# Graph layer with experts: the first seven mix tiles overlapped in three PSUM banks, and nine step iterations per expert block

**Profile.** How to read it: one execution, slowest core, us unless ns; L and a number is a source line. 1 busy time by engine, 2 the same in 40 slices (tenths; PEclk the granted TensorE clock), 3 DMA queues, 4 the chain that set the end, 5 groups by cost and what they waited for, 6 DMA issues and landing times.

```text
span 3260.6 us, 58539 instructions
## 1 busy us (share of the span) xinstructions
PE 2912.4 (89%) x17948; PEld 2575.1 (79%) x17948; DVE 2242.5 (69%) x5979; ACT 994.0 (30%) x1689; POOL 1953.7 (60%) x2003
## 2 busy tenths in 40 slices
PE   0799995667799999999999999999999999999988
PEld 0688884566688788888888888888888888878878
DVE  7576766566766767777776777777777777676723
ACT  2333330001133323333333333333332333333244
POOL 2566665777766666666665666666666666666500
PEclk9999997788899999999999999999999999999999
DMA  9899997778888887888878888788887888888844
GB/s 259 283 325 321 321 321 208 220 225 249 250 274 269 280 259 248 284 256 272 275 246 269 258 271 279 243 285 250 284 267 248 282 255 274 265 273 276 254 146 139
DMA packets 638057, 852.63 MB, mean 261 GB/s; under 512 B 63579, under 2 KB 515497, under 8 KB 637607
## 3 DMA queue, kind: packets, MB, share of 16 engines
q1 hardware_dynamic: 495087, 536.50, 50.6%
q0 software_dynamic: 95776, 262.27, 27.3%
q10 hardware_dynamic: 46872, 50.02, 4.5%
HBM read 542.52 MB, written 314.58 MB: 263 GB/s over the span
## 4 chain that ended last, share of the span: by engine, by line
PE 57%; DMA 15%; issue 11%; DVE 8%; POOL 4%; SPq 2%; ACT 1%; ACTq 1%; DVEq 0%; POOLq 0%; PEld 0%; PEldq 0%
PE PS L1869 55%; DMA steps<-normed_nodes,steps 12%; POOL steps L794 4%; DVE steps L1450 3%; DMA feed<-in_L_ffn_W_dram 1%; DVE h_low L1104 1%; DMA step_sums<-steps 1%; SPq L575 1%; PE PS L1939 1%; DVE feed L1104 1%; DMA feed<-step_sums 1%; DVE steps L1404 1%; DMA steps<-in_dst_dram 0%; DVE steps L1382 0%; SPq L545 0%
## 5 line engine op out<-in xcount | busy, mean ns | idle before, releaser
L794 POOL DMA_INDIRECT steps<-normed_nodes,steps x1968 | 1935.0, 983 | 1075.0 <-PE PS L1869 634.6
L1450 DVE SCALAR_TENSOR_TENSOR steps<-steps,PS 128x256 f32<-128x256 f32 x1968 | 942.2, 479 | 679.3 <-PE PS L1869 638.6
L1869 PE MATMUL PS<-steps 128*128 128x128 f32 x7872 | 1175.4, 287 | 215.9 <-DMA steps<-normed_nodes,steps 132.9
L1869 PEld LDWEIGHTS PS<-steps 128*128 128x128 f32 x7872 | 1081.4, 199 | 306.9 <-DMA steps<-normed_nodes,steps 131.5
L1869 PE MATMUL PS<-bases_s,feed 128*128 128x256 f32 x1568 | 370.3, 380 | 1.2 <-issue 1.2
L994 ACT ACTIVATE feed<-PS,bnc 128x512 f32<-128x512 f32 (+1 forms) x416 | 307.3, 751 | 172.2 <-PE PS L1869 168.3
L1404 DVE TENSOR_TENSOR steps<-steps 128x512 f32<-128x512 f32 x495 | 330.5, 688 | 4.3
L1869 PEld LDWEIGHTS PS<-bases_s,feed 128*128 128x128 f32 x1568 | 287.7, 191 | 35.9 <-issue 1.4
L1869 PE MATMUL PS<-w_one,feed 128*128 128x256 f32 (+1 forms) x980 | 286.5, 424 | 2.2 <-issue 2.2
L993 ACT ACTIVATE h_high<-PS,bnc 128x512 fp32r<-128x512 f32 (+1 forms) x208 | 156.5, 752 | 414.9 <-PE PS L1869 414.9
L1001 ACT COPY feed<-feed 128x1024 f32<-128x1024 f32 x98 | 206.3, 2105 | 225.5 <-DMA feed<-step_sums 207.8
(11 more groups left out here) (229 smaller groups left out, 2831.1 us busy)
## 6 DMA issues: line engine op xcount, KB each, us to landing
step_sums<-steps SPq DMA_DIRECT2D x492, 512.0 KB
split_in<-expert_split SPq DMA_DIRECT2D x104, 1024.0 KB, 8.3
feed<-step_sums SPq DMA_DIRECT2D x392, 128.0 KB
steps<-step_types SPq DMA_DIRECT2D x126, 256.0 KB
steps<-normed_nodes,steps POOLq DMA_INDIRECT x1968
w_zero<-in_L_ffn_Wo_dram SPq DMA_DIRECT2D x52, 256.0 KB
w_one<-in_L_ffn_Wo_dram SPq DMA_DIRECT2D x52, 256.0 KB
mixbuf<-mix_hidden SPq DMA_DIRECT2D x50, 256.0 KB
```

The costliest lines, as they stand in the source:

```text
L794: pool.indirect_dma_start(out=ring[:, k, :], out_offset=None, in_=xnD, in_offset=bass.IndirectOffsetOnAxis(ap=idxc[:, u, k:k + 1], axis=0) ...
L1450: dve.scalar_tensor_tensor(acc[:, k % ACCR, :], acc[:, (k - 1) % ACCR, :], keepc[:, k:k + 1], PS[:, a:a + C], ALU.mult, ALU.add).then_inc( ...
L1869: return pe.matmul(o, a, b, start=start, stop=stop)
```

**Old kernel.**

- median of 3 runs: 3264.34 us (3253.14 to 3267.98)
- span of the profiled execution: 3260.6 us, 58539 instructions
- TensorE busy: 2912.4 us, 89%
- VectorE busy: 2242.5 us, 69%
- ScalarE busy: 994.0 us, 30%
- GpSimd busy: 1953.7 us, 60%
- DMA: 852.63 MB, mean 261 GB/s

**Task.**

```python
def _L0_gnn_ref(h, src, dst, rel_type, norm, bases, w_comp):
    weight = jnp.einsum('rb,bio->rio', w_comp, bases)
    xw = jnp.einsum('ni,rio->nro', h, weight)
    msg = xw[src, rel_type] * norm
    return jax.nn.relu(jax.ops.segment_sum(msg, dst, num_segments=h.shape[0]))

def _L0_mix_ref(x, ...):
    Q, K = jax.nn.elu(q) + 1.0, jax.nn.elu(k) + 1.0        # q, k, v = x @ Wq, x @ Wk, x @ Wv, 8 heads
    KV = jnp.einsum('nshd,nshv->nhdv', K, v)
    Z = 1.0 / (jnp.einsum('nlhd,nhd->nlh', Q, K.sum(axis=1)) + ATT_EPS)
    msg = jnp.einsum('nlhd,nhdv,nlh->nlhv', Q, KV, Z) * L
    msg = _layernorm(msg.reshape(N, L, C) @ Wm, g1, b1)
    h = jax.nn.relu(jnp.concatenate([x, msg], axis=-1) @ W1) @ W2
    return x + _layernorm(h, g2, b2)

def _L0_ffn_ref(x, ...):                                   # 8 experts
    w = jax.nn.softmax(jnp.mean(x, axis=0) @ Wr + br, axis=-1)
    h = jax.nn.relu(_bn(jnp.einsum('bfd,edh->bfeh', x, W1) + b1, ...))
    h = jax.nn.relu(_bn(jnp.einsum('bfeh,ehk->bfek', h, W2) + b2, ...))
    return jnp.einsum('bfed,fe->bfd', jnp.einsum('bfeh,ehd->bfed', h, Wo) + bo, w)

xn = _layernorm(x)
x = x + gnn(xn, ...) + mix(xn, ...)
x = x + ffn(_layernorm(x), ...)
```

**Modification.** The four iterations with steps alone and the six with three mix tiles are gone. Block 0 now has 7 iterations (FORE) and mixes tiles 0 to 6 in them, a tile every 14 steps, so that up to three are under way, each in one of the PSUM banks 3, 4 and 5 in turn; its three combinations stand in its iterations 2, 3 and 4, and its rows are turned in iteration 5. Each later block has 9 iterations for 8, so that an expert starts every 18 steps for 16 and a mix tile every 36 for 32. The number of iterations is 123 as before (17 + 7 + 11 x 9 for 17 + 10 + 12 x 8). Later tiles of a block load their step sums in block iterations 1, 2 and 4, for 1, 2 and 4 of COMB before, now with a wait for the sums kept up to that iteration. The diff, cut to its core:

```diff
-BLK = 8
+BLK = 9
 SPAN = BLK * UN
 EXP_AT = SPAN // EXPERTS
 MIX_AT = SPAN // SUP
-COMB, TURN = (1, 2, 4, 5), (3, 6)
-PLAIN = 4
-M2_AT = M1_ITS + PLAIN
-FIRST = M2_AT + 2 * SIZES[0]
-ITERS = FIRST + (BLOCKS - 1) * BLK
+FORE_AT = M1_ITS
+FORE = 7
+FORE_TILES = AT[2]
+FORE_BANKS = 3
+def fore_at(n):
+    return 14 * n - 4
+BLOCK_ONE = FORE_AT + FORE
+ITERS = BLOCK_ONE + (BLOCKS - 2) * BLK
+def comb(b):
+    return (1, 2, 4, 5)[:SIZES[b]] if b else (2, 3, 4)
+def turns(b):
+    return tuple(t for t in ((3, (0, 1)), (6, tuple(range(2, SIZES[b])))) if t[1]) if b else ((5, (0, 1, 2)),)
+def its(b):
+    return BLK if b else FORE
+def mix_tiles(b):
+    if b == 0:
+        return [(n, fore_at(n)) for n in range(FORE_TILES)]
+    return [(AT[b + 1] + j, MIX_AT * j) for j in range(SIZES[b + 1])] if b + 1 < BLOCKS else []
+LOAD_IT = (0, 1, 2, 4)
...
+        def mix_bank(n, a=0, b=512):
+            return bank(B_MIX + (n % FORE_BANKS if n < FORE_TILES else 0), a, b)
...
@@ tensor @@
-            for it in range(M1_ITS, M2_AT):
-                for k in range(UN):
-                    step(it, k)
-                    if k == 3:
-                        coef_mm(it + 1)
             def mix_msg(n):
                 pe.wait_ge(sem("query_in"), 16 * (n + 1))
-                pe.wait_ge(sem("m2_mo"), LEAD + n)
+                pe.wait_ge(sem("m2_mo"), LEAD + (n if n >= FORE_TILES else max(n - FORE_BANKS + 1, 0)))
                 for h in range(KH):
-                    last = mm(bank(B_MIX, h * (P + 4), (h + 1) * (P + 4)), qt[:, h, :], kvb[:, h, :])
+                    last = mm(mix_bank(n, h * (P + 4), (h + 1) * (P + 4)), qt[:, h, :], kvb[:, h, :])
...
-            for n in range(SIZES[0]):
-                for half in range(2):
-                    it = M2_AT + 2 * n + half
-                    for k in range(UN):
-                        step(it, k)
-                        if k == 3:
-                            coef_mm(it + 1)
-                        mixing(n, half * UN + k, MIX)
...
-                    if b + 1 < BLOCKS and j < SIZES[b + 1]:
-                        mixing(AT[b + 1] + j, m, MIX)
-            block_its(FIRST, 0, None, True)
-            for b in range(1, BLOCKS - 1):
-                block_its(FIRST + BLK * b, b, b - 1, True)
-            block_its(None, BLOCKS - 1, BLOCKS - 2, True)
+                    for n, begun in mix_tiles(b):
+                        mixing(n, at_step - begun)
+            for b in range(BLOCKS - 1):
+                block_its(block_at(b), b, b - 1 if b else None)
+            block_its(None, BLOCKS - 1, BLOCKS - 2)
```

More of the change, by code:

```diff
@@ L76, with turn_steps, block_at, groups_before @@
 M1_BUFS = 3
-PLAIN = 4
-M2_AT = M1_ITS + PLAIN
-FIRST = M2_AT + 2 * SIZES[0]
-ITERS = FIRST + (BLOCKS - 1) * BLK
+FORE_AT = M1_ITS
[10 more added lines that the diff above has]
+    return tuple(t for t in ((3, (0, 1)), (6, tuple(range(2, SIZES[b])))) if t[1]) if b else ((5, (0, 1, 2)),)
+def turn_steps(b):
+    return {UN * i + (12 if len(js) < 3 else 10) + 2 * n: j for i, js in turns(b) for n, j in enumerate(js)}
+def its(b):
+    return BLK if b else FORE
+def block_at(b):
+    return BLOCK_ONE + BLK * (b - 1) if b else FORE_AT
+def groups_before(b):
+    return sum(len(turns(c)) for c in range(b))
+def mix_tiles(b):
+    if b == 0:
+        return [(n, fore_at(n)) for n in range(FORE_TILES)]
+    return [(AT[b + 1] + j, MIX_AT * j) for j in range(SIZES[b + 1])] if b + 1 < BLOCKS else []
 SETS = 4
@@ L620, in m1_it, with fore_its @@
                             load_m1(t + M1_BUFS)
-            def mix_it(it, n, half, tile, nxt):
-                for k in range(UN):
+            def fore_its(tiles):
+                for step in range(FORE * UN):
+                    i, k = divmod(step, UN)
+                    it = FORE_AT + i
                     if k % BATCH == BATCH - 1:
@@ L628, in mix_it @@
                         next_types(it)
[L629 to L634, removed]
+                    for n, begun in mix_tiles(0):
+                        m = step - begun
+                        if m == 9:
+                            load_query(n + 1, tiles[n + 1])
+                        if m == 30:
+                            load_shift(n, tiles[n])
+                        if m == 31:
+                            load_hidden(n + 1, tiles[n + 1])
+                    if step == 6:
+                        sp.wait_ge(sem("grow_in"), 48)
+                        sp.dma_start(last_row[:, :], lastD.rearrange("s a -> a s")).then_inc(sem("grow_in"), 16)
+                    if i == 1 and k == 4:
+                        sp.wait_ge(sem("grow_in"), 64)
+                        kept(it)
+                        load_agg(0, 0, tiles[0])
+                    if i in comb(0)[:-1] and k == 7:
+                        load_agg(0, comb(0).index(i) + 1, tiles[comb(0).index(i) + 1])
+                    if step == 100:
+                        load_layers(0, 0)
+                    if step == 104:
+                        load_third(0, 0)
+                    if step == 108:
+                        load_layers(0, 1)
             def block_its(it0, b, tiles, fed, prep):
@@ L657, in block_its @@
                         load_agg(b, 0, tiles[0])
[L658 to L673, removed]
+                    if prep and i in LOAD_IT[1:size(b)] and k == 7:
+                        if it0 is not None:
+                            kept(it0 + i)
+                        load_agg(b, LOAD_IT.index(i), tiles[LOAD_IT.index(i)])
+                    for e in range(EXPERTS):
+                        if step == EXP_AT * e + 12 and (prep or e < EXPERTS - 2):
+                            load_layers(EXPERTS * fed + e + 1, (e + 2) % EXPERTS)
+                        if step == EXP_AT * e + 4 and (prep or e < EXPERTS - 1):
+                            load_third(EXPERTS * at(fed) + size(fed) * e, (e + 1) % EXPERTS)
             sp.wait_ge(sem("grow_in"), 32)
@@ L1037, in expert_weights, with mixing @@
                 act.copy(wt[:, 0:SIZES[fed] * P], bank(B_O, 0, SIZES[fed] * P)[0:EXPERTS, :]).then_inc(sem("r_wt"), 1)
+            def mixing(n, m):
+                if m == 8:
+                    mix_turned_msg(n)
+                if m == 16:
+                    root(n, "msg", 0)
+                if m == 17:
+                    mix_normed(n)
+                if m == 19:
+                    mix_turned(n)
+                if m == 31:
+                    mix_hidden(n)
+                if m == 33 and n < FORE_TILES - 1:
+                    root(n, "base", 1)
             def block_its(b, fed, prep):
-                for step in range(SPAN):
+                cs = comb(b) if prep else ()
+                for step in range(its(b) * UN):
                     i, k = divmod(step, UN)
-                    j, m = divmod(step, MIX_AT)
-                    n = AT[b + 1] + j
-                    mixed = b + 1 < BLOCKS and j < SIZES[b + 1]
                     if fed is not None:
@@ L1079, in block_its @@
-                    if prep and i in TURN and k in (13, 15) and 2 * TURN.index(i) + k // 15 < SIZES[b]:
-                        row_turned(b, 2 * TURN.index(i) + k // 15)
-                    if prep and i == BLK - 1 and k == 1:
+                    if b > 0 and step % MIX_AT == 1 and (step == 1 or b + 1 < BLOCKS and step // MIX_AT < SIZES[b + 1]):
+                        root((AT[b + 1] if b + 1 < BLOCKS else TILES) + step // MIX_AT - 1, "base", 1)
+                    for n, begun in mix_tiles(b):
+                        mixing(n, step - begun)
@@ new lines, in block_its @@
+                    if i + 1 in cs and k == 14:
+                        agg_order(b, cs.index(i + 1), 0)
+                    if i in cs and k == 4:
+                        agg_order(b, cs.index(i), 1)
+                    for g, (at_it, js) in enumerate(turns(b)):
+                        if prep and i == at_it and k == 4:
+                            act.wait_ge(sem("b_var"), groups_before(b) + g + 1)
+                            act.activation(bnr[:, 1, js[0]:js[-1] + 1], bnr[:, 0, js[0]:js[-1] + 1], ACT.Sqrt
+                                           ).then_inc(sem("b_root"), 1)
@@ L1082, in block_its @@
+                    if prep and step - 1 in turn_steps(b):
+                        row_turned(b, turn_steps(b)[step - 1])
+                    if prep and i == its(b) - 1 and k == 1:
                         rows_high(b)
-                    if prep and i == BLK - 1 and k == 12:
+                    if prep and i == its(b) - 1 and k == 12:
                         act.wait_ge(sem("r_sub"), b + 1)
@@ L1556, in _, with num, moments @@
                     last_steps()
[L1557 to L1561, removed]
             mlink = Chain(dve, "mix_chain")
[L1565 to L1570, removed]
+            def num(n):
+                return mix_bank(n, 0, 2 * (P + 4)).rearrange("p (k n) -> p k n", k=KH)
+            def moments(n, which):
```

(95 more changed lines are left out.)

176 lines of the change are left out of this document (59 added, 117 removed).

**Forecast.** The prediction took TensorE to bound the blocks with experts, while the 18 iterations before them waited mainly for gathered rows. It summed 3264 - 232 (front) + 132 (eleven added block iterations) = 3164 us, range 3125 to 3210 us.

**Effect.** Change in run time: +1.0%.

The changed kernel takes 3300.77 us (median of 4 runs, 3292.09 to 3307.76) where the kernel before, timed beside it, takes 3266.16 us: ratio 1.0101, 95% interval 1.0077 to 1.0124. The forecast was 3164 us.

What follows compares the result with a forecast made beforehand.

Steps and rivals of the forecast that it cites:

- The step that failed: Eleven iterations moved into eleven blocks, one each, would cost 12 us apiece, +132 us in all.
- small waits for gathered rows: Blocks with experts: only 36 us of waits in ten blocks were for gathers, so little idle time would be added.
- the term that failed: Idle time in each added block iteration: some, within the 12 us taken beside 9.2 us of step products and 0.6 us of coefficients.
- the sign that was forecast: Whole kernel: faster, with a chance of 0.92 that it would be by over 0.5%.
- TensorE's work for the added iteration: Blocks with experts: each added iteration costs TensorE 9.2 us in step products and 0.6 us in coefficients.
- the packed front holds: Block 0: seven iterations carry seven mix tiles and three combinations in 163 us, three banks letting successive tiles' chains overlap.
- The slow alternative that was named: Blocks keep 25 us per iteration, +275 us, packed stretch 200 us through mix chain waits: 3344 us; slower had chance 0.04.
- The front's saving: Between projections and first block with experts: 395 us for 18 iterations removed, 163 us for seven kept, -232 us.
- A free third of TensorE in the front: The 18 iterations before the first block with experts leave TensorE idle a third of the time, waiting mainly for gathered rows.

**Why the prediction was wrong: the ninth iteration of a block cost 22 us, not 12.**

**The step that failed.** The prediction moved eleven iterations from a region where TensorE idles a third of the time into eleven blocks that TensorE bounds, at 12 us each: 9.9 us of its own work and 2 us of idle time. It took the small waits for gathered rows in the blocks, 36 us in ten, for slack, and gave no price to waits for VectorE. Measured, a block grew from 199.2 to 220.6 us, by 21.4 us, of which 11.5 were TensorE's work and 9.9 idle time, and the eleven blocks took 244 us more, not 132. So the term that failed is the idle time, 9.9 us for 2.

**The main cause: in a block of nine iterations TensorE waits longer on two suppliers at once, the gathered rows and VectorE's running sum.** In ten blocks its waits for rows rose from 36 to 64 us and those for the running sum from 11 to 50 us. Relieving them one after the other, in both kernels, gives the price of each:

| | block of 8 | block of 9 | added | of it TensorE's work, idle |
|---|---|---|---|---|
| forecast | 199.2 | 211.2 | 12 | 9.9, 2 |
| as measured | 199.2 | 220.6 | 21.4 | 11.5, 9.9 |
| gathers up to 16 steps ahead | 195.4 | 213.5 | 18.1 | 10.1, 8.0 |
| and VectorE's selection work mostly left out | 193.0 | 208.2 | 15.2 | 9.5, 5.7 |

Of the 9.4 us a block by which the forecast was short, 3.3 went with the longer lead and 2.9 more with the lighter VectorE; 3.2 us stay.

**The lead of the gathers.** The program lets gathers run eight steps ahead of TensorE, and since it waits for the rows of two steps at once, six steps stand between the release of a gather and its use: 9.2 us at the 1.53 us a step of the changed blocks. From release to landing a gather took 7.3 us (median), but 9.9 us at the 90th percentile, part of it because GpSimd issues only one per 1.25 us. So most rows are in time, and the late ones hold TensorE up. With gathers up to 16 steps ahead the changed kernel took 3196 us for 3301, its waits for rows in ten blocks were gone, and a block took 213.5 us. But the kernel before gained almost as much by the same edit, 3192 us for 3266: by the profiles some 42 us in its eleven blocks and 25 us in its thin iterations. So the lead explains why each kernel was slow, and only a third of the error in the ninth iteration.

**VectorE's work per step.** VectorE adds each step's product to the running sum and TensorE has four slots for those products, so where few other products stand between steps it waits for VectorE: with the long lead 62 us in ten blocks against 19 with eight iterations. With 18 us a block of VectorE's work on the selection matrices left out (155.3 to 137.7 us busy), those waits fell from 62 to 19 us and the changed kernel took 3140 us for 3168 of the kernel before treated alike: 28 us gained, the sign that was forecast and little over a quarter of the 100 us.

**What stays open.** With both relieved the ninth iteration still brings 5.7 us of idle time (8.9 for 3.2 a block); 1.5 of them is the wait for a turned row's copy on ScalarE, and moving that turn only moved the wait. Whether the rest is the order of waits on engines that work in order was not tested. Nor is it shown how much of the two reliefs overlaps: with the short lead the lighter VectorE brought 30 us, with the long one 56.

**What was right.** TensorE's work for the added iteration: 9.9 us forecast; 10.1 us measured with the long lead, 11.5 us with the short one, where the granted clock over the blocks was 0.985 for 0.991. That the packed front holds: 7 iterations do what 18 did. The slow alternative that was named, blocks keeping their pace of 25 us per iteration because the gathers' return and DMA set it, came close in number, 22.2 us for each added iteration, and half right in mechanism: the gathers' return was one of the limits, but DMA's rate was not (it moved 270 GB/s for 261 once the lead was longer), and the second limit, VectorE, was not in it. The outcome lay in what had been given a chance of 0.04.

**The front's saving was mis-sized by 30 us of 232.** The packed front was forecast at 163 us by the gathers' pace and the bytes and took 185.5 us (the 18 iterations before it took 387.6 us, not the 395 us used). TensorE was busy for 144 us of it at a granted clock of 0.82. At a granted clock of 0.94, with the long lead, the same front took 158.8 us with TensorE busy for 127.5 us; two kernels with the same front and lead at 0.87 and 0.88 took 170 and 169 us, and two with the short lead took 177 us at 0.90 and 184 us at 0.83. So this front was shorter where the clock was higher, with either lead; which of the two sets the other, and what each costs, these runs do not show. The granted clock stood at 0.54, near the lower of its two levels (1.2 of 2.4 GHz), in the slice from 520 to 540 us, where TensorE was busy for 9.28 us after 10.85 us in the slice before. With the long lead that slice was as low (0.55), but the ones after it stood at 0.91 to 1.00, against 0.74 to 0.98 with the short lead.

**Why the whole came out near nothing.** With either lead an iteration costs about as much in a block as it saves in the front, or more. At a lead of 8 the eleven removed from the front saved 202 us (18.4 each, the seven left being packed with more) and cost 244 in the blocks (22.2 each); at 16 they saved 203 us and cost 198 us. A free third of TensorE in the front was not time that could be had by moving steps: the steps were not TensorE's to pace, and with the long lead the plain ones go at the 1.25 us of GpSimd's gathers. That the placement of experts against iterations is the cause did not hold: experts aligned with the iterations took 3297 us with the short lead; with a second placement, mix tiles aligned too, it was 3284 us, and 3191 us with the long lead, for 3301 and 3196 us without.

**What to carry to other kernels.**

Before work is moved under a busy engine, multiply the steps that really stand between the release of a fetch and its use by the time per step, and compare that with the delay of the slow fetches, queueing included. Here a lead of eight steps left six, because one wait covered two steps: 9.3 us against 9.9 us for the slowest tenth, whatever TensorE's idle share said, and a depth of 12 alone was worth 2.2%. A small total of waits in a region at such an edge is not slack; when work there gets denser it grows. Then price the next supplier too, here VectorE with its four slots, and relieve both in both kernels before calling one the cause: the longer lead made each kernel faster, and the change was still worth nothing. And where a stretch follows a thin one, cost its TensorE work at the clock that was granted there, not at full speed.

**What the runs showed of the hardware that was not expected.**

- A gather of 128 rows of 1 KB occupied GpSimd for 0.95 us and the next began 0.30 us later, one per 1.25 us, with either lead; this alone sets 20 us for an iteration of 16, and the 18 thin iterations with the long lead took 20.1 us each.
- From issue to landing the gathers that were waited for took 7.0 us (median) in the changed kernel at a DMA share of 0.83; over all 720 second gathers of its ten blocks the median was 5.2 us, with 3.3 and 7.2 us at the 10th and 90th percentiles. The Trainium skill, "DMA: Bandwidth & Descriptors", section "Anatomy of one DMA — SWDGE (gpsimd) path", fits a transfer from GpSimd by 2.0 us plus its bytes divided by 436e3 bytes per us, which would be an estimate of 2.3 us for the 131072 bytes of a gather. The trace does not agree on a queue this loaded, and the measurement decides; no run here was made to show a gather on an idle queue.
- The knee is sharp: 6 steps of lead gave 3643 us, 8 gave 3266 us, 12 gave 3189 us and 16 gave 3192 us, so from 8 to 6 each step of lead cost some 190 us, and from 12 to 16 nothing was gained.
